# One largest-product operation for two tiles, quartered roots, paired result scales and four moved centrings in a quantized FFN

**Trace summary.** How to read it: one execution, slowest core, us unless ns; L and a number is a source line. 1 busy time by engine, 2 the same in 40 slices (tenths; PEclk the granted TensorE clock), 3 DMA queues, 4 the chain that set the end, 5 groups by cost and what they waited for, 6 DMA issues and landing times. The chain is left out here.

```text
span 271.0 us, 5476 instructions
## 1 busy us (share of the span) xinstructions
PE 227.2 (84%) x1862; PEld 135.5 (50%) x1862; DVE 225.6 (83%) x381; ACT 181.1 (67%) x308; POOL 198.9 (73%) x302
## 2 busy tenths in 40 slices
PE   0496987999994199999999758588979999999975
PEld 0142433544441166888777523255545666565654
DVE  3874895997899976756689999999996899999993
ACT  6443743469979846698962339949773996877733
POOL 8544779767989899997668256867897555977582
PEclk9999999999999559999999988999997999999999
DMA  6889966554459999999999400343449555558575
GB/s 194 268 216 249 343 202 194 176 185 146 148 203 186 218 217 218 216 195 220 217 186 205 35 2 0 48 83 74 101 86 157 120 130 138 116 119 173 123 155 168
DMA packets 78122, 43.55 MB, mean 161 GB/s; under 512 B 42509, under 2 KB 77709, under 8 KB 78095
## 3 DMA queue, kind: packets, MB, share of 16 engines
q1 hardware_dynamic: 78088, 43.22, 70.5%
q10 hardware_dynamic: 10, 0.03, 0.0%
HBM read 29.31 MB, written 4.49 MB: 125 GB/s over the span
## 5 line engine op out<-in xcount | busy, mean ns | idle before, releaser
L1129 PE MATMUL psum<-mixed,bparts 128*128 128x512 f16 x288 | 65.7, 387 | 14.8 <-POOL mixed L668 12.5
L1129 PEld LDWEIGHTS psum<-mixed,bparts 128*128 128x128 f16 x288 | 27.9, 98 | 50.7 <-POOL mixed L668 13.5
L815 POOL TENSOR_SCALAR toe<-toe,ptm 128x1024 f16<-128x1024 f32 x31 | 34.8, 1123 | 9.9 <-DVE ptm L1764 4.1
L1748 DVE TENSOR_TENSOR toe<-psum,raw 128x1024 f32<-128x1024 f32 x30 | 36.7, 1223 | 5.0 <-PE psum L1285 2.7
L1060 ACT ACTIVATE raw<-psum,gsc 128x1024 f32<-128x1024 f32 x32 | 35.8, 1118 | 2.6 <-PE psum L1285 1.4
L1285 PE MATMUL psum<-wgT,mixed 128*128 128x512 bf16 x128 | 34.5, 393 | 3.0 <-ACT raw L1060 3.0
L1752 DVE TENSOR_REDUCE ptm<-toe 128x1 f32<-128x1024 f32 x30 | 36.4, 1215 | 0.6
L1285 PE MATMUL psum<-wuT,mixed 128*128 128x512 bf16 x128 | 34.6, 395 | 0.0
L1221 PE MATMUL psum<-toe,zhi 128*32 128x128 f16 x448 | 26.6, 324 | 8.7 <-DVE zlo L1572 8.7
L1308 PE MATMUL psum<-wdT,toe 128*128 128x256 f16 x256 | 33.1, 273 | 0.0
L749 POOL TENSOR_TENSOR h<-h,bias 128x512 f32<-128x512 f32 x16 | 30.5, 1966 | 0.0
(11 more groups left out here) (216 smaller groups left out, 504.3 us busy)
## 6 DMA issues: line engine op xcount, KB each, us to landing
img<-in_x_dram SPq DMA_DIRECT2D x16, 768.0 KB, 6.7
toe<-filters SPq DMA_DIRECT2D x14, 512.0 KB, 9.5
out_dram<-h SPq DMA_DIRECT2D x32, 128.0 KB, 2.1
toe<-filters SPq DMA_DIRECT2D x14, 256.0 KB, 10.0
raw<-in_L_ffn_w_gate_dram SPq DMA_DIRECT2D x1, 1024.0 KB, 7.2
img<-in_L_ffn_w_up_dram SPq DMA_DIRECT2D x1, 1024.0 KB, 5.7
img<-in_L_ffn_w_down_dram SPq DMA_DIRECT2D x1, 1024.0 KB, 8.0
gray_b<-filters SPq DMA_DIRECT2D x2, 512.0 KB, 10.0
```

The lines of the kernel that those rows point to most:

```text
L815: pool.tensor_scalar(pq[:, n % QR, :], prod[:, n % PR, :], ptm[:, 2, n % TR:n % TR + 1], HMAGIC, op0=ALU.mult, op1=ALU.add).then_inc(s_pq, 1)
L1129: last = T.matmul(dst, bparts[:, bp, 3 * o + dx, :], gparts[:, u % PS, gp, :, dx:dx + H], start=(dx + i == 0), stop=(dx + i == 4))
L1748: V.tensor_tensor(prod[:, n % PR].rearrange("p (j n) -> p j n", j=2), psum[:, 2 + 2 * (n % 2):4 + 2 * (n % 2), :], gate[:, n % 2].rearrang ...
```

**Timings so far.**

| what | value |
|---|---|
| median of the runs | 270.11 us |
| the profiled execution | 272.77 us |
| span of its profile | 271.0 us |
| PE busy over the span | 227.2 us (84%) |
| DVE (VectorE) busy | 225.6 us (83%) |
| ACT (ScalarE) busy | 181.1 us (67%) |
| POOL (GpSimd) busy | 198.9 us (73%) |
| 170 to 180 us: PE, DVE, POOL busy; PE clock | 7.29, 10.00, 7.53 us; 1.00 |
| 180 to 190 us | 8.47, 9.72, 7.10 us; 1.00 |
| 190 to 200 us | 9.83, 9.50, 8.81 us; 1.00 |
| 200 to 210 us | 7.92, 7.60, 8.41 us; 0.83 |
| 210 to 220 us | 10.00, 9.19, 5.90 us; 1.00 |
| 240 to 250 us | 9.99, 8.89, 7.25 us; 1.00 |

**Reference program.**

```
def _act_quant(x):
    scale = 127.0 / jnp.clip(jnp.max(jnp.abs(x), axis=-1, keepdims=True), 1e-05)
    xq = jnp.clip(jnp.round(x * scale), -128.0, 127.0) / scale
    return x + jax.lax.stop_gradient(xq - x)

def _bitlinear(x, w):
    return jnp.einsum('bsi,oi->bso', _act_quant(x), _weight_quant(w))

h = h + ffn(_layernorm(h, axis=-1))        # w_gate, w_up: 1024x256, w_down: 256x1024
# ffn:
gate = jax.nn.silu(_bitlinear(x, w_gate))
up = _bitlinear(x, w_up)
return _bitlinear(gate * up, w_down)
```

**Patch.** The largest product of two tiles is taken by one VectorE operation over both, behind the second product. The largest centred values of a coming group are taken over two or four tiles. GpSimd takes the roots of the last sixteen tiles four at a time, at four places, where before it took them at once; it works out the result scales of two tiles at a time, behind the quantizing of the same two; and it centres tiles 4 to 7, which ScalarE did. TensorE turns tile 30 one step earlier.

```diff
--- before.py
+++ after.py
@@ -50,10 +50,13 @@
     CHAIN_AT = {8: 0, 10: 1}
     TOKENS_AT = {10: 0, 11: 1, 12: 2, 13: 3}
     STATE_AT = {0: 1, 1: 2, 2: 3, 4: 4, 6: 5, 8: 6, 10: 7}
+    GT = 8
+    ROOTS_AT = {9: 2 * GT, 11: 5 * GT // 2, 17: 3 * GT, 19: 7 * GT // 2}
     FIRST = 4
     LAST_BANKS = (6, 0, 1, 7)
     LAST = len(LAST_BANKS)
     TURN = 2
+    TURN_AT = {1: 30, 3: 31}
     YR = 4
     GS, PS = 4, 3
     CG = 16
@@ -65,15 +68,14 @@
     UB = 8
     UC = H // UB
     NT = B * S2
-    GT = 8
     LAG = 5
     HEADS_AT = {9: (0, 4), 10: (4, 7), 11: (7, 11), 12: (11, 14), 13: (14, 16)}
     CA = CG * (min(HEADS_AT) + 1)
     CB = H - CA
     STATS_IN = {2: (0, 3), 3: (3, 6), 4: (6, 8)}
-    LARGEST_IN = ({3: (0, 1), 4: (1, 2), 5: (2, 4)}, {1: (0, 1), 2: (1, 2), 3: (2, 3), 4: (3, 4)})
-    SCALES_IN = (5, 4)
-    CENTRE = ({1: (4, 8), 2: (8, 10), 3: (10, 13), 4: (13, 16)}, {0: (8, 10), 1: (10, 12), 2: (12, 14), 3: (14, 16)})
+    LARGEST_IN = ({3: ((0, 2),), 4: ((2, 2),), 5: ((4, 4),)}, {3: ((0, 4),), 5: ((4, 4),)})
+    SCALES_IN = (5, 5)
+    CENTRE = ({2: (8, 10), 3: (10, 13), 4: (13, 16)}, {0: (8, 10), 1: (10, 12), 2: (12, 14), 3: (14, 16)})
     FINE = 16
     TWO_PI = 2 * math.pi
     PI_A = 6.28125
@@ -830,13 +832,21 @@
                 pool.wait_ge(s_ysb, n + 2)
                 pool.tensor_tensor(h[:, n:n + 2, :], h[:, n:n + 2, :], ysb[:, n % YR:n % YR + 2, :], op=ALU.add).then_inc(s_out, 2)
 
+            def centre(tiles):
+                pool.wait_ge(s_mean, 1)
+                for n in tiles:
+                    pool.tensor_scalar(cen[:, n, :], h[:, n, :], nmean[:, n:n + 1], None, op0=ALU.add).then_inc(s_cen, 1)
+
             first_deviations()
             means(slice(FIRST, GT), 1)
+            centre(range(FIRST, GT))
+            means(slice(GT, 2 * GT), 1)
             variance(slice(FIRST, GT))
             deviations(slice(FIRST, GT))
-            means(slice(GT, 2 * GT), 1)
             group_scales(0)
             for n in range(NT + 1):
+                if n == NT - 1:
+                    quantize(n - 1)
                 if n > LAG + 1 and n % 2:
                     add_down(n - LAG - 2)
                 r, c = divmod(n, GT)
@@ -848,19 +858,15 @@
                     means(slice(2 * GT, NT), 2)
                 if n == 7:
                     variance(slice(2 * GT, NT))
-                if n == 9:
-                    deviations(slice(2 * GT, NT))
+                if n in ROOTS_AT:
+                    deviations(slice(ROOTS_AT[n], ROOTS_AT[n] + GT // 2))
                 if r < NT // GT - 1 and c == 6:
                     group_scales(r + 1)
-                if n == NT - 1:
-                    quantize(n - 1)
-                if n and n % 4 == 0 and n < NT:
-                    down_scales(n - 4, 4)
-                if n in (NT - 2, NT):
+                if n >= 2 and n % 2 == 0:
+                    if n < NT:
+                        quantize(n - 2)
+                        quantize(n - 1)
                     down_scales(n - 2, 2)
-                if n >= 2 and n % 2 == 0 and n < NT:
-                    quantize(n - 2)
-                    quantize(n - 1)
             add_down(NT - LAST - 2)
 
         @block.scalar
@@ -1077,6 +1083,8 @@
 
                 ready = r + first // GT + 1
                 act.wait_ge(s_mean, ready)
+                if not from_start(r, first, GT + 1):
+                    act.wait_ge(s_cen, GT - FIRST)
                 if from_start(r, first, 2 * GT):
                     act.wait_ge(s_xq, GT * r + stop - 2 * GT)
                 for i in range(first, stop):
@@ -1336,8 +1344,8 @@
                 for c in range(GT):
                     step(r, c)
             for c in range(LAG):
-                if c >= LAG - TURN - 1 and c < LAG - 1:
-                    turn(NT - LAG + c + 1)
+                if c in TURN_AT:
+                    turn(TURN_AT[c])
                 step(NT // GT, c, False)
 
         @block.vector
@@ -1665,12 +1673,13 @@
             def stats(r, i):
                 tail_stats(GT // 2 * r + i).then_inc(s_fst, 1)
 
-            def largest(r, i):
-
-                dve.wait_ge(s_cen, GT * r + i + 2 - FIRST)
+            def largest(r, i, count):
+
+                dve.wait_ge(s_cen, GT * r + i + count - FIRST)
                 if r >= 1:
                     dve.wait_ge(s_gsc, 3 * r)
-                V.tensor_reduce(fam[:, i:i + 2], cen_slots(r, i, 2), axis=AX.X, op=ALU.max, apply_absolute_value=True).then_inc(s_fam, 1)
+                V.tensor_reduce(fam[:, i:i + count], cen_slots(r, i, count), axis=AX.X, op=ALU.max, apply_absolute_value=True)\
+                    .then_inc(s_fam, count // 2)
 
             def token_scales_of(tiles, cols, s_xsc):
 
@@ -1721,7 +1730,7 @@
 
                 if r == 0 and c == 1:
                     for i in range(FIRST, GT, 2):
-                        largest(0, i)
+                        largest(0, i, 2)
                         yield
                     last_scales(0)
                     yield
@@ -1730,8 +1739,8 @@
                         stats(2, i)
                         yield
                 if r < NT // GT - 1:
-                    for i in range(*LARGEST_IN[min(r, 1)].get(c, (0, 0))):
-                        largest(r + 1, 2 * i)
+                    for i, count in LARGEST_IN[min(r, 1)].get(c, ()):
+                        largest(r + 1, i, count)
                         yield
                     if c == SCALES_IN[min(r, 1)]:
                         last_scales(r + 1)
@@ -1748,13 +1757,12 @@
                 V.tensor_tensor(prod[:, n % PR].rearrange("p (j n) -> p j n", j=2), psum[:, 2 + 2 * (n % 2):4 + 2 * (n % 2), :],
                                 gate[:, n % 2].rearrange("p (j n) -> p j n", j=2), op=ALU.mult).then_inc(s_prod, 1)
                 next(piece, None)
-                dve.wait_ge(s_prod, n + 1)
-                V.tensor_reduce(ptm[:, 0, n % TR:n % TR + 1], prod[:, n % PR, :], axis=AX.X, op=ALU.max,
-                                apply_absolute_value=True).then_inc(s_am, 1)
-                next(piece, None)
                 if n % 2:
                     at = slice(n % TR - 1, n % TR + 1)
                     am, sc, inv = (ptm[:, i, at] for i in (0, 2, 3))
+                    dve.wait_ge(s_prod, n + 1)
+                    V.tensor_reduce(am, prod[:, n % PR - 1:n % PR + 1, :], axis=AX.X, op=ALU.max, apply_absolute_value=True).then_inc(s_am, 2)
+                    next(piece, None)
                     dve.wait_ge(s_am, n + 1)
                     V.reciprocal(inv, am).then_inc(s_inv, 1)
                     next(piece, None)
```

**Outcome.** Run time went up by 2.5%.

The changed kernel takes 276.64 us (median of four runs, 276.05 to 277.74) against 270.14 us for the kernel before in the same session: a ratio of 1.0246, with a 95% interval from 1.02 to 1.0292. It is 6.5 us slower, where 2.8 us less were forecast. The span of the profile after is 275.7 us. Lines have moved: L1752 is now L1764, L1673 is L1681, L1304 and L1308 are L1312 and L1316, L815 is L817, L1764 is L1772.

The account below looks back on a forecast made before the run. TensorE was taken to set the FFN's pace, about 2.83 us a tile, unless starved by the scales-to-transpose chain. Terms -2.1 - 1.7 - 0.8 + 1.1 + 0.7 = -2.8 us gave 267.3 us, range 264.2 to 270.8.

Parts of the forecast that it names:

- The saving on VectorE: FFN's first third: joint largest over fifteen pairs saves 2.0 us, fewer small maxima 0.7 us; counted as minus 0.8 us.
- The later scales: Pair scales come about 1.1 us later; counted plus 1.1 us at the tail, plus 0.7 us for down projections elsewhere.
- The four centrings: At the start, four centrings move from ScalarE to GpSimd; counted as nothing.
- The roots in quarters: Near 200 us, each quarter root holds GpSimd about a quarter of 2.90 us, ending stall and clock dip.
- the stall and the clock dip near 200 us: TensorE idling up to 2.1 us, then eight products at low clock; both expected to go, minus 2.1 and 1.7 us.
- The other side: TensorE waits about 0.3 us in each of fifteen pairs, clock dip stays: about 272 us; slower given 0.17.

**Why the prediction was wrong.**

The changed kernel was forecast at 267.3 us and took 276.64 us against 270.14 us before. The main cause of the slowdown is that the largest magnitude of a pair's first tile is now taken behind the second tile's product. The joint operation alone, in the kernel before, took 275.84 us against 269.8 us, 5.6 us more by the ratio of 1.0207 (4.2 to 7.0 us by its interval; differences below are from such ratios too). Two single operations in the same late place, with four centrings of the start back on ScalarE, lose as well (274.88 us), and with the single operation back in its place the changed kernel takes 269.34 us.

- **The saving on VectorE.** The forecast took 2.30 us for the joint operation and 0.13 us saved a pair. It measured 2.283 us and 0.147 us. This was right, but worth nothing: the saved time became idle time. VectorE's busy time went from 225.6 to 224.9 us over the span, and its idle time ahead of the products rose from 5.0 to 8.9 us on the profile's page. The Trainium skill's page "Perfetto Trace Analysis", section "Optimizing Scalar/DVE Operations", says that grouping into larger operations can raise throughput if the engine is saturated. The trace agrees on the throughput, 147 ns a pair; here a result that another engine waits for was put off at the same time.
- **The later scales.** The forecast said 1.1 us later, and it was 1.1 us (2.88 to 4.01 us from the odd product's start to the scales). It priced this at 1.1 us in the tail and 0.7 us elsewhere. This is the step that failed: with the centrings on ScalarE the joint operation costs 4.2 us, and alone in the kernel before 5.6 us. In the traces with the centrings on ScalarE it costs 3.2 us from the first product of the FFN to the thirtieth, since the chain of scales, quantizing and transpose had hardly any slack within the five tiles to the down projection (even with the single operation some down projections wait, up to 1.7 us). With two tiles more slack no down projection waits for a transpose and that cost falls to 1.2 us. In the tail behind it the joint operation costs 2.4 us instead of 1.1 us: TensorE idles 2.38 us instead of 1.26 us, and then two down projections run in a stretch of mean clock 0.66 (part of it at 1.2 GHz instead of 2.4 GHz), in 1.83 and 1.85 us instead of 1.04 us each. The two parts are 5.6 us in the traces, 1.4 us more than by the ratios; by as much the trace with the joint operation reached its first product sooner, for a cause that stays open. With the joint operation alone in the kernel before, the tail loses 1.1 us and no clock, although TensorE idles 2.93 us there; that kernel turns tile 30 a step later. Why the clock fell in the one tail and not in the other is not shown, as the earlier turn by itself was not tried.
- **The four centrings.** They were counted as nothing. This step failed too: they cost 3.5 us beside the joint operation (276.64 against 272.9 us). They take 3.64 us on GpSimd, where ScalarE takes 1.69 us, and stand ahead of the roots and scales that GpSimd works out before the first quantizing. The first down projection waits 4.5 us instead of 1.5 us, and the clock from 170 to 180 us is 0.77 instead of 1.00. Beside the single operation the times with the centrings on GpSimd and on ScalarE, 269.34 and 268.55 us, differ by 0.4 us by the ratios, which have intervals of about 0.9 us to each side. The traces of these two do not show the early loss made up: it is 2.7 us at the ninth product and 2.2 us at the thirtieth. But the first of them is of an execution of 271.04 us, 1.7 us above that kernel's median, so what is usually lost there stays open.
- **The roots in quarters.** The forecast took 3.8 us off for the stall and the clock dip near 200 us. They went: from 190 to 215 us the longest wait for a transpose is 0.8 us instead of 2.1 us, and the clock at 200 to 210 us is 1.00 instead of 0.83. But a quarter root takes 1.03 us, not 2.90 / 4 = 0.73 us, and other waits for transposes stay. With the single operation and the centrings put back as they were, all the rest of the change, the quartered roots among it, is worth 1.1 us (268.55 us, ratio 0.996). What the roots give by themselves was not tried.
- **The other side.** The forecast named late transposes in most pairs as the way to a slower kernel, at 272 us. The mechanism was right; its price of 0.3 us a pair left out the tail and the centrings, and the clock dip near 200 us that it kept did go.

Taken back one after the other, the centrings give 3.5 us, the joint operation 4.2 us, and the rest is worth 1.1 us. That these make up the measured loss follows from the way they are counted and shows nothing further. The first two are not independent: taken in the other order the joint operation costs 7.3 us beside the centrings, and the centrings alone 0.4 us.

**What to carry to other kernels.**

Joining two operations in a pipelined loop saves their overhead but delays the first result until the second input is there; measure the slack of what waits for it before counting the saving. Here 147 ns of work were saved and 1.1 us of lateness bought, on a chain of scales, quantizing and transpose that already made its consumer wait (7.4 us in all in the kernel before). Work moved to an engine that looks free must be placed against what stands behind it in that engine's order: four centrings ahead of the first quantizing cost 3.5 us here.

**What the runs showed of the hardware that was not expected.**

A small VectorE operation can take five times its time. The three scales of eight columns (L1689) have a mean of 799 ns in the kernel after, and 227 ns in the kernel before; one of them in the timeline after, with the GpSimd instruction of that moment:

```profile
179.25 1.12 POOL L817 TENSOR_SCALAR toe<-toe,ptm 128x1024 f16<-128x1024 f32 x1
179.38 1.01 DVE L1689 TENSOR_SCALAR xr<-fam 128x8 f32<-128x8 f32 x1
```

It ends at 180.39 us, just behind GpSimd's quantizing at 180.37 us. In the nine traces 18 such scales start while a quantizing is under way: 16 of them end 0.02 to 0.03 us behind it, after 210 to 1010 ns, and the other two take 162 and 171 ns. Of the nine that start at other times eight take 159 to 193 ns. The Trainium skill's page "SBUF — State Buffer", section "SBUF: two separate sides", says that VectorE in a two-port mode and GpSimd hold a shared pair of ports as an exclusive lock for a whole instruction. The trace agrees with such a wait, but no run here shows in which mode the scale ran, or took the overlap away by itself. In the kernel after 3 x (799 - 227) ns = 1.7 us of VectorE's time is in it.

A root also costs less than in proportion to its width: 1.03 us for four columns, 1.66 us for eight and 2.90 us for sixteen, so that four quarters take 4.1 us of GpSimd where one operation took 2.9 us.
